# Issuing the transfer of the rows of maxima from ScalarE, behind its own copy, and not from SyncE

### Which function is being tuned?

```python
scores = jnp.einsum('bhqd,bhkd->bhqk', qh, kh) / scale
m = jnp.max(scores, axis=-1, keepdims=True)
e = jnp.exp(scores - m)
probs = e / jnp.sum(e, axis=-1, keepdims=True)
attn = jnp.einsum('bhqk,bhkd->bhqd', probs, vh)
```

### What does the change do?

At every `turn_max`, ScalarE waits for its own copy into `m_tr` to be complete and issues the transfer into `q_st` itself. SyncE no longer waits for that copy, other than at item 0, where the loads of the later weights, the fourth input and the rotation table still stand behind it.

```diff
@@ SyncE
                 if kind == "turn_max":
-                    sp.wait_ge(e_done, E_AT[at] + 1)
-                    sp.dma_start(q_st[n % Q_RING][M_ROW:M_ROW + PARTS], m_tr[n % RING][:]).then_inc(m_stacked[n % RING], 16)
                     if n == 0:
+                        sp.wait_ge(e_done, E_AT[at] + 1)
 
                         sp.dma_start(w[:, W_FIRST:N_W], weights[:, W_FIRST:N_W]).then_inc(rest_in, 16)
@@ ScalarE
                 if kind == "turn_max":
                     act.activation(m_tr[n % RING][:], ps_e16[0:PARTS * H, E_AT[at] % E_RING, 0, 0:S], ACT.Copy).then_inc(e_done, 1)
+                    act.wait_ge(e_done, E_AT[at] + 1)
+                    act.dma_start(q_st[n % Q_RING][M_ROW:M_ROW + PARTS], m_tr[n % RING][:]).then_inc(m_stacked[n % RING], 16)
```

### What did one profiled run look like?

One profiled execution on the slowest core, in us unless ns is written; L12 is line 12 of the kernel. 1 busy time (PEld: TensorE's weight loads), 2 busy tenths in 40 slices (PEclk: granted clock), 3 DMA queues, 4 the chain that ended last, 5 costly groups with the idle time before them and its releaser, 6 DMA issues.

```text
span 471.0 us, 7795 instructions
## 1 busy us (share of the span) xinstructions
PE 373.8 (79%) x2864; PEld 196.6 (42%) x2864; DVE 311.9 (66%) x682; ACT 271.4 (58%) x379; POOL 222.4 (47%) x252
## 2 busy tenths in 40 slices
PE   3167987585579387999779996999889868899886
PEld 1044453242234144444344453545533534545354
DVE  3176879769979997978627971897741749181540
ACT  6863643156134421676745666566787868677642
POOL 8232677339549952556444644362654646010110
PEclk9577998689579867999979999999999999999999
DMA  6367330013103030030042003120121223100001
GB/s 194 111 182 246 90 109 13 0 49 123 34 6 100 1 98 2 6 102 1 15 125 68 1 1 106 33 77 9 40 66 21 64 59 100 26 19 6 22 1 45
DMA packets 36737, 27.96 MB, mean 59 GB/s; under 512 B 12495, under 2 KB 35727, under 8 KB 36444
## 3 DMA queue, kind: packets, MB, share of 16 engines
q1 hardware_dynamic: 36700, 27.47, 19.4%
HBM read 5.53 MB, written 1.05 MB: 14 GB/s over the span
## 4 chain that ended last, share of the span: by engine, by line
PE 41%; DVE 23%; ACT 14%; POOL 6%; DMA 6%; SPq 5%; issue 5%; ACTq 0%; DVEq 0%; POOLq 0%
PE ps_o L901 10%; DVE hat L668 8%; PE ps_v L842 7%; DVE negm L727 7%; PE ps_e L868 5%; ACT e L608 5%; SPq L428 4%; DMA q_flat<-m_tr 3%; PE ps_v L934 3%; PE ps_e L796 2%; DMA k_flat<-k 2%; PE ps_e L926 2%; PE ps_v L848 2%; PE ps_e L877 2%; PE ps_v L915 2%
## 5 line engine op out<-in xcount | busy, mean ns | idle before, releaser
L608 ACT ACTIVATE e<-ps_e 77x1024 f32<-77x1024 f32 (+2 forms) x192 | 148.9, 807 | 95.9 <-PE ps_e L868 41.0
L727 DVE TENSOR_REDUCE negm<-ps_v 128x6 f32<-128x462 f32 (+5 forms) x272 | 153.4, 614 | 61.3 <-PE ps_v L842 35.0
L901 PE MATMUL ps_o<-e,v_st 128*32 128x512 f32 (+3 forms) x768 | 83.2, 508 | 5.2 <-POOL e L531 1.9
L524 POOL TENSOR_TENSOR e<-e,weight_t 77x1024 f32<-77x1024 f32 x26 | 61.9, 2400 | 31.0 <-ACT e L608 31.0
L842 PE MATMUL ps_v<-k_flat,q_flat 125*128 125x512 bf16 (+3 forms) x256 | 63.3, 318 | 13.9 <-DVE negm L727 9.2
L531 POOL TENSOR_SCALAR_AFFINE_SELECT e<-e 128x256 f32<-128x256 f32 x96 | 39.7, 415 | 56.4 <-ACT e L608 55.6
L868 PE MATMUL ps_e<-q_flat,k_flat 128*128 128x512 bf16 (+3 forms) x256 | 55.4, 306 | 4.0 <-DMA q_flat<-m_tr 2.4
L668 DVE TENSOR_SCALAR hat<-res,mv,rstd 128x128 f32<-128x128 f32 x64 | 54.3, 908 | 3.0 <-POOL rstd L502 3.0
L367 POOL TENSOR_TENSOR rot<-rot,tab 128x512 f32<-128x512 f32 (+1 forms) x28 | 27.6, 1007 | 52.6 <-ACT rot L571 52.6
L502 POOL TENSOR_TENSOR rstd<-var,minus_half 128x4 f32<-128x4 f32 x16 | 16.7, 1043 | 64.3 <-DVE var L662 64.1
L848 PE MATMUL ps_v<-causal,ident 128*128 128x128 bf16 (+2 forms) x176 | 45.0, 256 | 0.0
(11 more groups left out here) (114 smaller groups left out, 539.0 us busy)
## 6 DMA issues: line engine op xcount, KB each, us to landing
q_flat<-q SPq DMA_DIRECT2D x108, 128.0 KB
k_flat<-k SPq DMA_DIRECT2D x36, 128.0 KB
kc_flat<-kc SPq DMA_DIRECT2D x72, 19.2 KB
w<-in_weights SPq DMA_DIRECT2D x1, 1088.0 KB, 5.5
h_tr<-in_x_t SPq DMA_DIRECT2D x4, 256.0 KB, 3.2
resb<-in_x SPq DMA_DIRECT2D x4, 256.0 KB, 4.8
tab<-in_rope SPq DMA_DIRECT2D x1, 1024.0 KB, 8.8
out<-res SPq DMA_DIRECT2D x4, 256.0 KB, 2.3
```

Of the source, the lines that this page charges most:

```text
L524: pool.tensor_tensor(both, both, weight_t[:, :].unsqueeze(1).broadcast_to([SK, 2, S]), ALU.mult)\
L608: act.activation(e[0:keys, place % 2, 2 * u:2 * u + 2, 0:cols], ps_e[0:keys, E_AT[at] % E_RING, :, 0:cols], ACT.Exp).then_inc(e_done, 1)
L727: dve.tensor_reduce(negm[n % RING][:, t, h:h + heads], src[:, 0:heads * keys].rearrange("p (h k) -> p h k", h=heads), AX_X, ALU.max, negat ...
L901: ins = pe.matmul(ps_o[32 * j:32 * j + 32, S - cols:S], v_st[n % RING][:, at_v:at_v + 32], e[:, place % 2, j, 0:cols], start=first, stop=l ...
```

### How fast was the old version?

| what | before |
|---|---|
| time, median of 3 runs | 474.67 us (474.31 to 478.04) |
| the profiled execution's own time | 472.73 us |
| its span | 471.0 us |
| TensorE, busy | 373.8 us (79%) |
| VectorE, busy | 311.9 us (66%) |
| ScalarE, busy | 271.4 us (58%) |
| GpSimd, busy | 222.4 us (47%) |
| share of the chain that ended last: TensorE, VectorE, ScalarE, DMA, SyncE's queue | 41%, 23%, 14%, 6%, 5% |
| transfer of the maxima (`q_flat<-m_tr`) on that chain | 3% |

### Faster or slower?

The kernel now needs 0.62% more time.

| | before | after |
|---|---|---|
| median of 20 runs | 475.26 us (471.55 to 479.94) | 481.50 us (475.26 to 486.68) |
| ratio, 95% interval | | 1.0062 (1.0036 to 1.0089), slower by less than 1% |
| the profiled execution's own time | 472.73 us | 483.67 us |
| its span | 471.0 us | 481.9 us |

The ratio leaves out the runs that are more than 1.5% above the fastest of the same kernel, 10 of the 20 after, while the medians hold all of them.

The account below looks back on a forecast made before the run. The prediction took the kernel to be bound by latency where the change acts. Gains of about 2.1 us against losses of about 1.4 us made it 0.7 us faster, 474.0 us, range 470.3 to 477.3.

Parts of the forecast that it names:

- moving the issue hardly makes the maxima land earlier: At the maxima's transfer: SyncE already issues it 0.01 us after the copy ends, so landing would hardly come earlier.
- TensorE's waits for them stay, less 0.5 us at item 0: TensorE's waits for the maxima, 2.4 + 1.9 us over six items, stay, less perhaps 0.5 us at item 0.
- What the change removes is SyncE's detour: At the key stacks: without SyncE's 0.76 us issue of the maxima they start sooner, gaining 0.7 (item 6) and 0.9 us (item 5).
- the forecast gain of 1.6 us: At the key stacks of items 5 and 6: the forecast gains of 0.9 and 0.7 us taken together.
- the key stack's gain eaten by contention: Part of the rival of + 9 us, 483 us: contention takes the key stack's gain; slower by over 1% had chance 0.10.
- What it adds is ScalarE time: At all twelve items: ScalarE's wait and issue, about 0.85 us each, 10 us in all, mostly hidden; on the chain at item 8.
- 1.4 us on it in all: Losses from ScalarE's added time: 0.85 us at item 8's exps and some 0.5 us at items 7, 9 and 10.
- ScalarE's time on the chain at nearly all items for 483 us: ScalarE's 0.85 us reaches the chain at nearly all twelve items: + 9 us; slower by over 1% had chance 0.10.

### Why was the prediction wrong?

It forecast 474.0 us, within 470.3 to 477.3; the measured median is 481.50 us, 1.0062 of before (1.0036 to 1.0089).

**The step that failed: "moving the issue hardly makes the maxima land earlier", and so TensorE's waits for them stay, less 0.5 us at item 0.** The 0.5 us was read rightly (SyncE issued 0.54 us after the copy's end there), though the waits it was read beside are of items 4 to 11. But this looked at when SyncE issued the transfer, and not at what stood behind that issue in SyncE's queue. At item 0 these are loads of 1088, 256, 38.5 and 1024 KB. In the kernel before, the maxima were issued 0.82 us ahead of them on one queue and landed in 3.91 us. On ScalarE's queue they landed in 7.68, 8.12 and 7.62 us in the three executions where the loads were issued 0.00 to 0.30 us behind them. This is the main cause of the measured outcome. With ScalarE issuing all transfers but those of items 5 and 6 the kernel took 1.0148 of the time before (1.0086 to 1.0210), 481.83 us; with item 0's put back on SyncE as well, and nothing else changed, 1.0000 (0.9963 to 1.0037), 476.06 us (on another chip, each beside its own runs of the kernel before). On one chip, putting item 0 alone back took the whole change from 482.81 to 478.42 us. With the loads held back until the maxima had landed, the transfer took 4.13 us with ScalarE still issuing, so the loads are what it loses to, not the issuing engine.

The traces' records of single packets show how it loses. In two of these three executions not one of the maxima's 51 packets moved before all 128 packets of the first load had started, and in the third only 6 did; the first of them moved 4.26 to 4.68 us after the issue. With a lead of 1.82 us, or with the loads held back, the first moved after 1.51 and 1.83 us. Issuing in the same moment was not enough: both issues began at 38.42, but ScalarE's took 1.33 us and SyncE's 0.35 us, and the load's first packet moved at 39.39, the maxima's at 43.10.

The Trainium skill, DMA: Bandwidth & Descriptors, section Queues, rings and completion order, states that SyncE and ScalarE each own one row of rings on the same 16 DMA engines, and that an engine takes turns between rows that have work, draining a whole packet, typically 9 to 17 descriptors, before it switches. By that rule a transfer on a second queue meets loads on the engines that one queue would have kept behind it. The trace agrees, 3.91 us against 7.62 to 8.12, and the turns there were long: up to the whole first load, 128 rows over 16 engines, went ahead of the maxima.

The cost at item 0 is not the same in every run, because it is a race. SyncE reaches the loads when it has issued a key stack, at 36.1 to 36.7 us in the five executions with item 0 on ScalarE and no hold; ScalarE's copy ends between 34.5 and 38.7 us. How late the copy is follows from four small steps of VectorE on the maxima: they take 0.20 to 0.23 us each alone and 0.95 to 1.22 us beside a GpSimd addition. One step met the addition in the execution where the maxima had a lead of 1.82 us, two in those with leads of 0.30 and 0.40 us, and all four in the two with no lead. The lead of 0.40 us was already enough for TensorE's first exp to show no wait for the maxima.

A lost race lasts, and it also keeps the lateness that led to it. At the copy of item 4 the three executions that lost it are 2.99, 6.54 and 8.28 us behind the kernel before; their copies at item 0 had been 0.50, 3.11 and 3.44 us late. The other six are 0.17 to 1.37 us behind, among them two whose copy at item 0 was 2.36 and 2.54 us late but whose transfer SyncE issued (0.58 and 0.46 us left). TensorE, idle for 2.1 to 2.6 us before its first exp in the three, also ran longer at the lower of its two granted clocks (1.2 and 2.4 GHz): the stretch at 0.50 around item 0 lasts 13.6, 13.6 and 17.0 us there, and 10.3 us in the kernel before.

That the long runs of these kernels are those that lost the race is argued: the three executions took 478.77, 483.65 and 483.67 us, the two with the longer leads 473.11 and 474.25 us, but these are of several programs, and none is a pair of a long and a short run of one. With item 0 alone on ScalarE three of ten runs lay over 480 us (ratio 1.0021, interval 0.9970 to 1.0072), with items 0, 5 and 6 eight of twelve, with items 5 and 6 alone none of twelve. But with item 0 put back alone, and with the loads held back, three of ten lay over 480 us too (up to 482.53 and 482.73), and two of 17 runs of the kernel before on one of the chips (480.11 and 480.30). How often the race is lost was not measured.

**"What the change removes is SyncE's detour": 0.7 and 0.9 us gained at the key stacks of items 6 and 5.** The start moved as forecast: the first key transfer went out 0.21 us after the copy's end at item 6, 0.87 us before. The landing went the other way. The last of the nine key transfers landed 5.97 to 6.50 us after its issue in all twelve cases (items 5 and 6 in six traces) with ScalarE issuing the maxima beside it, and 3.92 to 5.13 us in the eight with SyncE. In the two profiles the stack of item 6 landed 10.74 us after the end of ScalarE's copy before (at 292.96), and 11.65 us after it now (at 299.04). With only items 5 and 6 moved the kernel took 1.0038 of the time before (1.0011 to 1.0064): the forecast gain of 1.6 us is a loss of about 1.8 us (0.38% of 475). This is the second part of the outcome, and a rival in the prediction had named it in passing ("the key stack's gain eaten by contention").

SyncE's issues are not what the stack waits for. The first row is of the kernel before, the other two of the kernel after, each from the window of item 6's stack, 2 us long (busy time of each engine, granted clock, DMA share, GB/s):

```profile
287.00:289.00 2.00, 1.90 (x16) 1.21 (x14) 0.69 (x1) 2.00 (x3) 1.92 (x2) 1.00 0.54 165
...
291.00:293.00 2.00, 1.63 (x13) 1.07 (x13) 0.00 (x0) 1.69 (x3) 2.00 (x2) 1.00 0.54 156
293.00:295.00 2.00, 1.40 (x11) 0.67 (x9) 0.69 (x1) 1.89 (x3) 1.92 (x3) 1.00 0.55 157
```

The share of the DMA engines stands at 0.54 to 0.55 in the middle of the stack, before and after. The Trainium skill, DMA: Bandwidth & Descriptors, section Why a DMA increments its semaphore by 16 and not by 1, states that a transfer uses the largest number of engines, at most 16, that divides the outer sizes of both its sides; for the 8 destination rows and 128 source rows of a key transfer that is 8. The trace agrees: a key transfer makes 136 packets, (1275 - 51) / 9, which fits 128 rows and one for each of 8 engines, and a little over half of 16 engines are busy. At that same share less was moved: over the 5 us that begin 3 us after the end of item 6's copy, 156 to 159 GB/s in the six traces with ScalarE issuing its maxima, and 163 to 170 GB/s in the four with SyncE. So the stack starts sooner, fills the same engines, and runs slower. Why it runs slower when it and the maxima come from two queues was not shown.

**"What it adds is ScalarE time", 0.85 us at each item, and at item 8 on the chain.** This held. The issue took 0.73 to 0.76 us of ScalarE's time at eleven of the twelve items, 1.33 us at item 0. At item 8 the exps begin 1.45 us after the copy's start, 0.49 us before: 0.96 us, forecast 0.85. From the copy of item 8 to that of item 9 it is 27.97 to 27.99 us in five executions with ScalarE issuing (29.51 in a sixth) and 26.99 to 27.01 us in four with SyncE. With only items 1 to 4 and 7 to 11 on ScalarE the kernel took 1.0000 of the time before (0.9963 to 1.0037), so this term is too small to be measured in the whole. The prediction had put 1.4 us on it in all.

**The rival, ScalarE's time on the chain at nearly all items for 483 us,** names a time in the range of the long runs with the wrong main cause: with nine of the twelve issues on ScalarE no loss was measured.

**The parts do not add up.** By the medians of all runs, each beside its own runs of the kernel before, the whole change cost 6.2 and 8.6 us on two chips, item 0 alone 1.4, items 5 and 6 alone 1.4, and the other nine 0.3. But items 1 to 11 together cost 4.2 us, items 0, 5 and 6 together 6.4, and all but items 5 and 6 together 6.6. How much of this is the race at item 0, lost by chance in more or fewer of few runs, and whether the parts act on each other, stays open.

One part of the profiled difference need not be the change's. After item 6's stack the granted clock of TensorE is 0.58 from 299 to 306 us in the profile after, a mean of its two levels, and 1.00 from 293 to 300 us in that of before. The kernel in which only items 1 to 4 and 7 to 11 are on ScalarE, with the ratio 1.0000, shows 0.57 from 292 to 299 us, with item 6 issued by SyncE, so the drop does not take the new issuer there. Ahead of it TensorE had idled 2.62 and 2.01 us in these two, waiting for the keys, and 1.76 us in the kernel before, whose clock stayed.

### What carries over to other kernels?

Before a small, urgent transfer is moved to another engine's queue, look at what stands behind it on the queue it leaves: here one queue kept it ahead of the large loads, and on a second queue it came behind up to the whole first load. Either leave such a transfer where it is, or let the loads wait for its landing. And before counting on an earlier issue, see whether the transfers behind it are bound by issue; here a DMA share that stood level at 0.54 to 0.55 through the middle of the stack said that they were not.

### What did the runs show of the hardware that was not expected?

Moving one 48 KB transfer to the second queue doubled its landing time, 3.91 to 7.62 us and more, when about 2.4 MB of loads were issued within 0.30 us of it, and not when they waited (4.13 us). Even with both issued in the same moment, the first of its packets moved only when all 128 packets of the first load had started, 4.68 us after the issue.

ScalarE's first issue of a transfer took 1.33 to 1.64 us in every kernel, whether that was item 0, 1 or 5, and each later one 0.73 to 0.76 us.

Nine key transfers of 128 KB landed 11.5 us after the end of ScalarE's copy, in the mean over twelve cases, when the 48 KB beside them came from another queue, and 10.9 us over eight cases when those came ahead of them on their own queue, although in the first case their first issue came 0.7 to 1.1 us sooner. The DMA share in the stack was 0.53 to 0.55 in both, and the rate at item 6 156 to 159 against 163 to 170 GB/s.
